# Opening of an eight-core network kernel: last pair of x in two transfers, logits read from PSUM without a bias, parts of 512 elements, projection as four products of 32 columns

## Chip, cores and metric

The kernel runs on one Trainium2 chip, the same program on all 8 cores, each with its own image of the batch as the output. The metric is the device time of the slowest core in microseconds. TensorE is written PE below, VectorE DVE, ScalarE ACT, GpSimd POOL; SyncE (SP) issues the transfers.

## What is computed

x is 8 x 64 x 32 x 32. Four residual layers follow each other, each on a group normalisation of x (32 groups of 2 channels):

```python
x = x + _L0_conv_ref(_gn(x), ...)   # local attention, 3 x 3 window, 8 heads
x = x + _L1_conv_ref(_gn(x), ...)   # whitening and channel gate
x = x + _L2_conv_ref(_gn(x), ...)   # state space scan along the pixels
x = x + _L3_conv_ref(_gn(x), ...)   # two small convolutions
```

The change lies mostly in L0, whose reference is, in short:

```python
kv = jnp.einsum('cd,bdxy->bcxy', w_kv, x)
k, v = (kv[:, :DIM_HEAD], kv[:, DIM_HEAD:])
sim = jnp.einsum('hld,bdxy->bhlxy', queries * scale, k)
sim_u = _unfold(sim, mask_value, H, W) + rel_pos_bias     # 9 neighbours
attn = jax.nn.softmax(sim_u, axis=3)
out = jnp.einsum('bhljxy,bdjxy->blhdxy', attn, _unfold(v, 0.0, H, W))
out = jnp.einsum('oc,blcxy->bloxy', w_out, out.reshape(...))
```

One query per head is learned and constant, so the logits are a product of x with 8 vectors. The normalisation's scale is folded into the weights. Its shift adds to the logits a number that depends only on image and head, and to the values a number that depends on image and channel.

## The kernel before

All five engines have their own instruction list, written out by hand; semaphores order them. x lies as 128 partitions (2 images x 64 channels) by 4 pairs by 1024 pixels.

**First normalisation.** SP loads the four pairs of x, 512 KB each, and then the constants (L375 to L381). PE runs one 512-column product on each pair as it lands (`warm_pe`, L389) and some products whose results are not used (`fill`, L394). DVE takes the statistics of each half pair (`bn_stats`, L415, L416), merges them when all are there (`bn_aggr`, L311), makes the mean square (L313 to L315), and PE averages over the group (`gn_pe`, L363). DVE (`gn_var_dve`) and ACT (`gn_act`) make the scale `ga` and DVE the shift `gb` (L325). The weights of the logits (`simWs`, L430) and of the values (`vWs`, L432) are scaled by `ga`.

**Logits.** L810 makes the shift of the logits in PSUM, L821 the logits, for 17 rows of each half of the image. ACT (L727) and DVE (L941) copy them to `simp` with the shift added, DVE takes the maximum (L946), ACT the exponential `es` (L768), PE turns it strip by strip (L858) and ACT copies it to `eT` (L772).

**Values.** `values(half, q)` (L829) makes 512 pixels of two pairs as two products of 64 columns, ACT copies them to `vcm` with the shift (`evac_values`, L733), PE turns ten strips of them in parts of 4, 4 and 2 (`values_turned`, L840), and ACT copies each part to `vT` (`evac_turned`, L740).

**Attention loop.** A strip is two rows of pixels; `ue` is a strip's values weighted by `es` for 8 heads, in two halves of heads `hh`. DVE makes strips 1 and 0 (L986), POOL the strips 3, 5, 7, 8, 9, 11, 13, 15 (L696), ACT and DMA shift copies to the strips between (L755, L749, L1815). PE makes the denominators (L869), copied by ACT (L777). Then come 16 units i, block i // 2 and half of heads i % 2. For each, PE's `conv(i)` sums the weighted values with the position taps (L889, 8 products of 32 columns, four at a time side by side), DVE divides (`normal`, L958) and turns (`turn`, L968), with a reciprocal (L981) for every second unit, and PE projects (`project`, L908, 2 products of 64 columns side by side). PE's list is `conv(i + 1)`, `project(i - 1)`, `conv(i + 2)` and so on; `conv(i)` waits for `on_ready` of unit i - 3, and `turn(i)` for the projection of unit i - 2. The sums go back into x by way of ACT and POOL, or DVE (L975). The statistics of the second normalisation follow inside and right behind the loop on DVE (L1005, L1015, L1020, and L311 to L325 a second time).

L1, L2 and L3 follow; in L2 a scan on DVE takes most of the time. They get other semaphore names from the change and the same instructions.

## Time and profile before

| | us |
|---|---|
| median of 3 runs | 198.43 (197.76 to 199.19) |
| the profiled execution, its own time | 197.51 |
| its span on the slowest core (core 4) | 195.7 |
| spans of the 8 cores | 193.5 to 195.7 |
| busy PE / DVE / ACT / POOL | 163.9 / 149.4 / 101.6 / 88.1 |

The span is the time from a core's first to its last instruction; the execution's time has 1.8 us more around it. The busy time of PE counts a product from its start to its modelled end, so products that run side by side or stand in line are not told apart by it. The timeline gives for each group of instructions its start, its duration from the first start to the last end, and in brackets the idle time of the engine before it with what released it. A product in f32 stands there as two records (two passes over its columns), so `x16` at L889 is one unit's 8 products. PEld is the loading of weights. All numbers are of core 4.

### The profile page before, as it was taken

The numbers are of one execution on the slowest core, as the hardware profiler recorded it, in microseconds if no ns is written. First come the engines' busy times: TensorE is split into PE (matmuls) and PEld (weight loads), VectorE is DVE, ScalarE is ACT, GpSimd is POOL, SyncE is SP. The second block draws the span as 40 slices with busy tenths as digits, with TensorE's granted clock in tenths as the row PEclk, the third lists the DMA queues.
The fourth block names the chain that finished last, engine by engine and source line by source line (L and its number), as shares of the span: only waits on it lengthen the run. The fifth ranks groups of instructions, "written<-read, shape, count | busy, mean of one in ns | idle before, by whom it ended". The sixth has DMA issues, their size and how long they took to land. (4 is left out here: it accounts for less than half of the span.)

```text
span 195.7 us, 2885 instructions; the slowest of 8 cores (193.5 to 195.7 us)
## 1 busy us (share of the span) xinstructions
PE 163.9 (84%) x1085; PEld 78.6 (40%) x1089; DVE 149.4 (76%) x234; ACT 101.6 (52%) x165; POOL 88.1 (45%) x59
## 2 busy tenths in 40 slices
PE   0889996999999979989999979867465576999992
PEld 0255542222122114676366432643242334437480
DVE  0578299699999999957633699999999999953700
ACT  2003877689844163342056898875755746604110
POOL 2000019999999209602005604776757667500000
PEclk9999999999999999999999999999999999999998
DMA  5992001710555000000120024000000000000002
GB/s 154 251 313 92 0 0 27 164 30 0 111 107 107 3 0 0 3 0 2 11 100 0 0 51 98 17 0 0 0 0 0 0 3 2 0 0 0 0 0 57
DMA packets 2894, 8.33 MB, mean 43 GB/s; under 512 B 512, under 2 KB 1024, under 8 KB 2560
## 3 DMA queue, kind: packets, MB, share of 16 engines
q1 hardware_dynamic: 2720, 8.01, 16.3%
q8 instruction: 9, 0.15, 0.3%
q10 hardware_dynamic: 160, 0.13, 0.3%
q14 instruction: 5, 0.04, 0.1%
HBM read 4.47 MB, written 0.26 MB: 24 GB/s over the span
## 5 line engine op out<-in xcount | busy, mean ns | idle before, releaser
L1716 POOL TENSOR_TENSOR hc<-hS,cs 128x1024 f32<-128x1024 f32 (+1 forms) x17 | 35.6, 2097 | 23.0 <-ACT cs L1638 10.5
L696 POOL TENSOR_TENSOR ue<-eT,vT 128x1024 f32<-128x1024 f32 x16 | 31.1, 1984 | 27.0 <-DVE ue L986 27.0
L1706 DVE TENSOR_TENSOR_SCAN hS<-da,PS 128x1024 f32<-128x1024 f32 x16 | 36.6, 2286 | 1.5
L889 PE MATMUL PS<-ue,taps 128*32 128x512 f32 x256 | 30.8, 598 | 3.2 <-issue 3.2
L1513 PE MATMUL PS<-cst,hc 128*128 128x128 f32 x104 | 14.2, 278 | 15.5 <-POOL hc L1716 15.5
L1638 ACT ACTIVATE cs<-PS 128x1024 f32<-128x1024 f32 x15 | 15.4, 1024 | 14.4 <-PE PS L1507 14.4
L958 DVE TENSOR_TENSOR on<-PS,rdT 128x1024 f32<-128x1024 f32 x16 | 19.4, 1215 | 2.6 <-issue 1.3
L968 DVE STREAM_TRANSPOSE oTs<-on 128x1024 f32<-128x1024 f32 x16 | 19.9, 1245 | 0.5
L1513 PEld LDWEIGHTS PS<-cst,hc 128*128 128x128 f32 x104 | 11.2, 140 | 21.4 <-POOL hc L1716 21.4
L1698 DVE TENSOR_TENSOR PS<-dtu,PS 128x1024 f32<-128x1024 f32 x16 | 19.3, 1208 | 0.0
L1631 ACT ACTIVATE da<-dt,An 128x1024 f32<-128x1024 f32 x16 | 18.3, 1142 | 0.0
L889 PEld LDWEIGHTS PS<-ue,taps 128*32 128x32 f32 x256 | 6.9, 109 | 23.9 <-issue 23.1
L908 PE MATMUL PS<-oTs,pa 128*64 128x512 f32 x60 | 16.2, 618 | 0.0
L749 ACT ACTIVATE ue<-ue 64x1024 f32<-64x1024 f32 x12 | 12.5, 1054 | 3.5 <-POOL ue L696 3.3
L389 PE MATMUL PS<-x 128*128 128x512 f32 x8 | 6.3, 874 | 6.3 <-DMA x<-in_x 6.3
L399 PE MATMUL PS<-sel 128*128 128x512 bf16 x40 | 10.1, 379 | 0.3 <-issue 0.2
L703 POOL TENSOR_TENSOR x<-x,ad 128x512 f32<-128x512 f32 x5 | 6.4, 1297 | 8.4 <-ACT ad L763 8.4
L1507 PE MATMUL PS<-stack,sel 96*128 96x512 bf16 x30 | 8.9, 379 | 0.0
L415 DVE BATCH_NORM_STATS2 st<-x 128x6 f32<-128x512 f32 x4 | 2.8, 694 | 7.6 <-DMA x<-in_x 7.5
L368 ACT ACTIVATE gv<-gv,cst 128x4 f32<-128x4 f32 x2 | 0.6, 297 | 14.7 <-DVE gv L321 14.7
L539 ACT ACTIVATE xT<-PS 128x512 f32<-128x512 f32 x8 | 4.5, 594 | 6.8 <-PE PS L532 6.8
L1492 PE MATMUL PS<-stack,sel 96*128 96x512 bf16 x26 | 7.8, 383 | 0.0
(315 smaller groups left out, 278.0 us busy)
## 6 DMA issues: line engine op xcount, KB each, us to landing
ue<-ue SPq DMA_DIRECT2D x5, 512.0 KB, 4.2
x<-in_x SPq DMA_DIRECT2D x4, 512.0 KB, 7.6
cst<-in_consts SPq DMA_DIRECT2D x1, 512.0 KB, 10.8
rope<-in_rope SPq DMA_DIRECT2D x1, 512.0 KB, 4.3
pb<-in_pack_b SPq DMA_DIRECT2D x1, 414.0 KB, 10.3
sel<-in_select SPq DMA_DIRECT2D x1, 288.0 KB, 11.0
taps<-in_band SPq DMA_DIRECT2D x1, 256.0 KB, 9.4
stack<-xhi SPq DMA_DIRECT2D x4, 64.0 KB, 2.0
```

The costliest lines, as they stand in the source:

```text
L696: G.tensor_tensor(*weighted(s, hh), ALU.mult).then_inc(u_pool, 1)
L749: S.activation(ue[64:128, s % U_RING, heads, :], ue[0:64, (s + 1) % U_RING, heads, :], ACT.Copy).then_inc(u_up, 1)
L889: ins = E.matmul(PS[32 * c:32 * c + 32, bank + r, :], taps[:, hh * HH + c, r, :], ue[:, at:at + 2, hh * HH + c, :], start=True, stop=True, ...
L908: ins = E.matmul(PS[64 * b2:64 * b2 + 64, BK_O + blk % 2, :], A["woT"].rearrange("p (a o) -> p a o", a=2)[:, hh, :], o4[:, :, b2, :, :], s ...
L958: V.tensor_tensor(on[:, i % ON_RING, :, :, :].rearrange("p x b d -> p (x b) d"), PS[:, BK_CV[i % CV_RING]:BK_CV[i % CV_RING] + 2, :].rearr ...
L968: V.transpose(oTs[:, i % ON_RING, :, :, :].rearrange("p (e r) b w -> p r e (b w)", r=2), on[:, i % ON_RING, :, :, :].rearrange("p (r e) b ...
L1513: ins = E.matmul(PS[:, BK_Y + i // 4, (i % 4) * P:(i % 4 + 1) * P], a[:, i * P:(i + 1) * P], K["ident"], is_transpose=True, start=(first a ...
L1631: S.activation(da[:, n % RING, :], dt[:, :], ACT.Exp, scale=An[:, n:n + 1]).then_inc(da_done, 1)
L1638: S.activation(cs[:, n % CS_RING, :], banks(BK_Y if n == 0 else BK_C), ACT.Copy).then_inc(cs_ready, 1)
L1698: V.tensor_tensor(banks(b_bank(n)), dtu[:, :], banks(b_bank(n)), ALU.mult).then_inc(bu_done, 1)
L1706: V.tensor_tensor_scan(hS[:, n % RING, :], da[:, n % RING, :], banks(b_bank(n)), 0.0, ALU.mult, ALU.add).then_inc(scan_done, 1)
L1716: G.tensor_tensor(hc[:, n % HC_RING, a], hS[:, n % RING, a], cs[:, n % CS_RING, a], ALU.mult).then_inc(hc_done, 1)
```

## The change

It has five parts.

1. The last pair of x is loaded in two transfers of 256 KB. Each pair's statistics are merged as soon as they are there, with a link (a wait for the instruction before) ahead of the merge. The mean square is one multiplication, `msq`; PE averages with two products instead of one. `fill(6)` is gone. This form of the mean square is used for the second normalisation too.
2. The logits get no shift. Their products L810 and the copies to `simp` are gone. DVE takes the maximum from PSUM, ACT the exponential from PSUM in two instructions of 64 partitions, into `es`, whose border POOL sets to 0. `simWs` is made ahead of `gb`.
3. The first half of the values is copied to `vcm` by DVE instead of ACT. The second half is computed behind the denominators.
4. The turned values come in parts of 2, 2, 4 and 2 strips; the first two parts alternate with the two parts of `es`, each 512 elements to copy.
5. The projection is four products of 32 columns, each at its own quarter of the array, instead of two of 64.

The core of the first part:

```diff
-
-            for g in range(PAIRS):
-                ins = V.bn_aggr(mv[:, g, :], st[:, g, 0:parts, :])
-            dve_link(eng, ins)
-            V.tensor_copy(pk[:, :, 0], mv[:, :, 0])
-            dve_link(eng, V.tensor_tensor(pk[:, :, 1], mv[:, :, 0], mv[:, :, 0], ALU.mult))
-            V.tensor_tensor(pk[:, :, 1], pk[:, :, 1], mv[:, :, 1], ALU.add).then_inc(gn_sums, 1)
+        def gn_sums_dve(eng):
+
+            V.tensor_tensor(msq[:, :], mv[:, :, 0], mv[:, :, 0], ALU.mult).then_inc(gn_sums, 1)
+
+        def averages(k):
+
+            return PS[:, 7, 0:8].rearrange("p (g s) -> p g s", s=2)[:, :, k]
 
         def gn_var_dve(eng, i):
             eng.wait_ge(gn_avg, i + 1)
-            dve_link(eng, V.tensor_copy(gm[:, :, :], PS[:, 7, 0:8].rearrange("p (g s) -> p g s", s=2)))
-            dve_link(eng, V.tensor_tensor(gt[:, :], gm[:, :, 0], gm[:, :, 0], ALU.mult))
-            V.tensor_tensor(gv[:, :], gm[:, :, 1], gt[:, :], ALU.subtract).then_inc(gn_var, 1)
+            dve_link(eng, V.tensor_copy(gm[:, :], averages(0)))
+            dve_link(eng, V.tensor_tensor(gt[:, :], gm[:, :], gm[:, :], ALU.mult))
+            V.tensor_tensor(gv[:, :], averages(1), gt[:, :], ALU.subtract).then_inc(gn_var, 1)
 
         def gn_shift_dve(eng, i):
             eng.wait_ge(gn_rstd, i + 1)
-            ins = V.scalar_tensor_tensor(gb[:, :], gm[:, :, 0], -1.0, ga[:, :], ALU.mult, ALU.mult)
-            ins.then_inc(gb_ready, 1)
-            eng.wait_ge(gb_ready, i + 1)
+            V.scalar_tensor_tensor(gb[:, :], gm[:, :], -1.0, ga[:, :], ALU.mult, ALU.mult).then_inc(gb_ready, 1)
...
-            E.matmul(PS[:, 7, 0:8], K["gnavg"], pk[:, :, :], start=True, stop=True).then_inc(gn_avg, 1)
+            E.matmul(PS[:, 7, 0:8], K["gnavg"], mv[:, :, :], start=True, stop=False, skip_group_check=True)
+            E.matmul(averages(1), K["gnavg"], msq[:, :], start=False, stop=True, skip_group_check=True).then_inc(gn_avg, 1)
...
-            for g in range(PAIRS):
+            for g in range(PAIRS - 1):
                 eng.dma_start(x[:, g, :], xv[:, g, :]).then_inc(load_x[g], 16)
+            for i in range(2):
+                px = slice(i * HALF, (i + 1) * HALF)
+                eng.dma_start(x[:, PAIRS - 1, px], xv[:, PAIRS - 1, px]).then_inc(load_x[PAIRS - 1 + i], 16)
...
-            fill(6)
...
                 V.bn_stats(st[:, g, 0, :], x[:, g, 0:HALF])
-                ins = V.bn_stats(st[:, g, 1, :], x[:, g, HALF:T])
+                if g == PAIRS - 1:
+                    eng.wait_ge(load_x[PAIRS], 16)
+                dve_link(eng, V.bn_stats(st[:, g, 1, :], x[:, g, HALF:T]))
+                ins = V.bn_aggr(mv[:, g, :], st[:, g, 0:2, :])
             dve_link(eng, ins)
-            gn_sums_dve(eng, 0, 2)
+            gn_sums_dve(eng)
...
-            gn_shift_dve(eng, 0)
+            eng.wait_ge(gn_rstd, 1)
             V.tensor_tensor(simWs[:, :, :], simW[:, :, :], ga[:, :].unsqueeze(2).broadcast_to([P, PAIRS, 64]),
                             ALU.mult).then_inc(ws_ready, 1)
+            gn_shift_dve(eng, 0)
             V.tensor_tensor(vWs[:, :, :], vW[:, :, :].rearrange("p b d -> p (b d)").unsqueeze(1)
                             .broadcast_to([P, PAIRS, 2 * DH]),
                             ga[:, :].unsqueeze(2).broadcast_to([P, PAIRS, 2 * DH]), ALU.mult).then_inc(ws_ready, 1)
-            eng.wait_ge(bias_ps, 1)
-            V.tensor_copy(bias0[:, 0:1], PS[:, 3, 0:1]).then_inc(bias0_ready, 1)
```

Logits, values and ACT's list:

```diff
-        BK_V = (0, 2, 7)
+        BK_V = (0, 1, 2, 7)
+        V_PARTS = (slice(0, 2), slice(2, 4), slice(4, 8), slice(8, 10))
...
-            eng.wait_ge(vT_ready, TURNED.index(s) // 4 + 1)
-
-        def evac_logits(hf, plus):
-
-            r0, p = 1 - hf, slice(64 * hf, 64 * hf + 64)
-            return plus(simp[p, r0:r0 + HR - 1, :],
-                        PS[p, 0:2, :].rearrange("p k n -> p (k n)")[:, 0:(HR - 1) * W].rearrange("p (r w) -> p r w", w=W),
-                        bias0[p, 0:1])
+            eng.wait_ge(vT_ready, 1 + sum(TURNED.index(s) >= part.stop for part in V_PARTS))
+
+        def logits(p):
+
+            return PS[p, 0:2, :].rearrange("p k n -> p (k n)")[:, 0:(HR - 1) * W]
 
         def l0_pool(eng):
-            pool_link(eng, G.memset(simp[:, :, :], NEG))
...
-            eng.wait_ge(pads0, 1)
-            eng.wait_ge(bias0_ready, 1)
-            eng.wait_ge(sim_ps, 3)
-            evac_logits(0, lambda dst, a, bias: S.activation(dst, a, ACT.Identity, bias=bias)).then_inc(sim_ready, 1)
-            eng.wait_ge(bias0_ready, 2)
             eng.wait_ge(pads0, 2)
...
-            for q in range(QUADS):
-                evac_values(0, q)
+            eng.wait_ge(pads0, 1)
             eng.wait_ge(smax_ready, 1)
-            S.activation(es[:, :, :], simp[:, :, :], ACT.Exp, bias=smax[:, 0:1]).then_inc(es_ready, 1)
-            evac_turned(0)
+            for hf in range(2):
+                p = slice(64 * hf, 64 * hf + 64)
+                S.activation(es[p, 1 - hf:HR - hf, :].rearrange("p r w -> p (r w)"), logits(p), ACT.Exp,
+                             bias=smax[p, 0:1]).then_inc(es_ready, 1)
             for k in range(2):
                 eng.wait_ge(eT_ps, k + 1)
                 S.activation(eT[:, :, 4 * k:4 * k + 4, :, :].rearrange("p f k b h -> p k f (b h)"),
                              PS[:, 6 + k, :].rearrange("p (k f n) -> p k f n", k=4, f=2), ACT.Copy).then_inc(eT_ready, 1)
-            for q in range(QUADS):
-                evac_values(1, q)
+                evac_turned(k)
             eng.wait_ge(den_ps, 1)
             S.activation(rdT[:, :, :, :, :, :].rearrange("p h f k x b -> p (h f k x b)"), PS[:, BK_O, :],
                          ACT.Copy).then_inc(den_ready, 1)
+            evac_values(1, 0)
             copied_low(0)
+            evac_values(1, 1)
+            evac_turned(2)
             copied_low(1)
-            evac_turned(1)
-            evac_turned(2)
+            evac_turned(3)
```

PE's list ahead of the loop:

```diff
+        def wo_part(hh, c):
+
+            return A["woT"].rearrange("p (a o) -> p a o", a=2)[:, hh, 32 * (c % 2):32 * (c % 2) + 32]
+
...
-            eng.wait_ge(gb_ready, 1)
-
-            for i in range(2):
-                for hf in range(2):
-                    for q in range(QUADS):
-                        g, r0 = 2 * q + i, 64 * hf + 32 * q
-                        ins = E.matmul(PS[r0:r0 + 32, 3, 0:1], simW[:, g, 32 * q:32 * q + 32], gb[:, g:g + 1],
-                                       start=(i == 0), stop=(i == 1), tile_position=(0, r0))
-            ins.then_inc(bias_ps, 1)
...
-                eng.wait_ge(v_ready, 2 if k == 0 else 4)
-                eng.wait_ge(sim_ready, 2)
-                for i, s in enumerate(TURNED[4 * k:4 * k + 4]):
+                if k < 2:
+                    eng.wait_ge(v0_ready, 2)
+                else:
+                    eng.wait_ge(v_ready, 2)
+                for i, s in enumerate(TURNED[V_PARTS[k]]):
...
+            eng.wait_ge(gb_ready, 1)
...
-            eng.wait_ge(bias0_ready, 2)
-            values(1, 0)
-            values_turned(0)
-            for _ in range(3):
-                E.matmul(PS[:, 6, 0:P], x[:, 0, 0:P], x[:, 0, 0:P], start=True, stop=True)
-            eng.wait_ge(es_ready, 1)
+            eng.wait_ge(es_ready, 2)
             for k in range(HS):
                 ins = E.transpose(PS[:, 6 + k // 4, (k % 4) * P:(k % 4 + 1) * P], es[:, 2 * k:2 * k + IN_ROWS, :], K["ident"])
                 if k % 4 == 3:
                     ins.then_inc(eT_ps, 1)
-            values(1, 1)
+                    values_turned(k // 4)
```

The loop, and DVE's part ahead of it:

```diff
-                    eng.wait_ge(v_ready, 2)
+                    eng.wait_ge(v0_ready, 2)
                 else:
-                    eng.wait_ge(vT_ready, i)
+                    eng.wait_ge(vT_ready, i + 1)
...
-                for b2 in range(2):
-                    ins = E.matmul(PS[64 * b2:64 * b2 + 64, BK_O + blk % 2, :], A["woT"].rearrange("p (a o) -> p a o", a=2)[:, hh, :],
-                                   o4[:, :, b2, :, :], start=(hh == 0), stop=(hh == 1))
+                for c in range(4):
+                    ins = E.matmul(PS[32 * c:32 * c + 32, BK_O + blk % 2, :], wo_part(hh, c), o4[:, :, c // 2, :, :],
+                                   start=(hh == 0), stop=(hh == 1), tile_position=(0, 32 * c))
                 ins.then_inc(wo_ps, 1)
+            eng.wait_ge(bias0_ready, 1)
+            values(1, 0)
             conv(0)
-            values_turned(1)
+            values(1, 1)
+            values_turned(2)
             for i in range(UNITS):
                 if i + 1 < UNITS:
                     conv(i + 1)
                     if i == 0:
-                        values_turned(2)
+                        values_turned(3)
...
-            eng.wait_ge(pads0, 1)
             eng.wait_ge(sim_ps, 4)
-            evac_logits(1, lambda dst, a, bias: V.tensor_scalar(dst, a, bias, None, ALU.add)).then_inc(sim_ready, 1)
-            eng.wait_ge(bias_ps, 2)
-            V.tensor_copy(bias0[:, 1:], PS[:, 2, 0:QUADS]).then_inc(bias0_ready, 1)
-            eng.wait_ge(sim_ready, 2)
-
-            dve_link(eng, V.tensor_reduce(smax[:, :], simp[:, :, :].rearrange("p r w -> p (r w)"), axis=AXX, op=ALU.max))
+            dve_link(eng, V.tensor_reduce(smax[:, :], logits(slice(0, P)), axis=AXX, op=ALU.max))
             V.tensor_scalar(smax[:, :], smax[:, :], -1.0, HEADROOM, ALU.mult, ALU.add).then_inc(smax_ready, 1)
+            eng.wait_ge(bias_ps, 1)
+            dve_link(eng, V.tensor_copy(bias0[:, :], PS[:, 2, 0:QUADS]))
+            eng.sem_inc(bias0_ready, 1)
+            for q in range(QUADS):
+                eng.wait_ge(v_ps, q + 1)
+                V.tensor_scalar(vcm[:, q, 1:1 + H // 2, :].rearrange("p r w -> p (r w)"), PS[:, 4 + q, :],
+                                bias0[:, q:q + 1], None, ALU.add).then_inc(v0_ready, 1)
...
-            gn_sums_dve(eng, 1, 3)
+            for g in range(PAIRS):
+                ins = V.bn_aggr(mv[:, g, :], st[:, g, 0:3, :])
+            dve_link(eng, ins)
+            gn_sums_dve(eng)
             V.tensor_tensor(ms[:, :], mv[:, :, 0], shift[:, :], ALU.add)
             gn_var_dve(eng, 1)
             gn_shift_dve(eng, 1)
+            eng.wait_ge(gb_ready, 2)
```

In the semaphores of L2 (`lc_ps`, `lsq_ready`, `lv_ps`, `lr_ready`, `mix_ready`, `pjb_ps`) two are merged into one with higher counts; no instruction moves there.

PE's list before, from the values to the loop. L829 are the value products, L840 the turned values, L858 the turned exponentials, L869 the denominators, L889 a unit of convolution, L908 a projection; L855 are products without use:

```order
L829 MATMUL PS<-x,vWs 64x512 x6
L840 MATMUL PS<-cst,vcm 128x128 x8
L855 MATMUL PS<-x 128x128 x3
L858 MATMUL PS<-cst,es 128x128 x8
L829 MATMUL PS<-x,vWs 64x512 x2
L869 MATMUL PS<-eT,taps 32x8x16 x16
L889 MATMUL PS<-ue,taps 32x512 x8
L840 MATMUL PS<-cst,vcm 128x128 x8
L889 MATMUL PS<-ue,taps 32x512 x8
L840 MATMUL PS<-cst,vcm 128x128 x4
L889 MATMUL PS<-ue,taps 32x512 x8
L908 MATMUL PS<-oTs,pa 64x512 x2
```

The same place of the change, where L820 are the value products, L833 the turned values, L847 the turned exponentials, L858 the denominators, L878 a unit of convolution and L897 a projection:

```order
L820 MATMUL PS<-x,vWs 64x512 x4
L847 MATMUL PS<-cst,es 128x128 x4
L833 MATMUL PS<-cst,vcm 128x128 x4
L847 MATMUL PS<-cst,es 128x128 x4
L833 MATMUL PS<-cst,vcm 128x128 x4
L858 MATMUL PS<-eT,taps 32x8x16 x16
L820 MATMUL PS<-x,vWs 64x512 x2
L878 MATMUL PS<-ue,taps 32x512 x8
L820 MATMUL PS<-x,vWs 64x512 x2
L833 MATMUL PS<-cst,vcm 128x128 x8
L878 MATMUL PS<-ue,taps 32x512 x8
L833 MATMUL PS<-cst,vcm 128x128 x4
```

The four value products of the image's second half now stand behind the denominators, two ahead of the first unit of convolution and two behind it. The eight turned values that stood between the first and the second unit still stand there, now with two of those value products ahead of them.

ACT's list before, at the same place (L733 values to `vcm`, L740 turned values, L772 turned exponentials, L777 denominators, L755 the copies that fill strip 2's lower half, L749 a strip's upper half):

```order
L727 ACTIVATE simp<-PS,bias 64x544
L733 ACTIVATE vcm<-PS,bias 128x512 x2
L768 ACTIVATE es<-simp,smax 128x576
L740 ACTIVATE vT<-PS 128x1024
L772 ACTIVATE eT<-PS 128x4x2x64 x2
L733 ACTIVATE vcm<-PS,bias 128x512 x2
L777 ACTIVATE rdT<-PS 128x512
L755 ACTIVATE ue<-ue 64x1024 x2
L740 ACTIVATE vT<-PS 128x1024
L740 ACTIVATE vT<-PS 128x512
L749 ACTIVATE ue<-ue 64x1024 x3
```

And of the change (L763 exponentials, L767 turned exponentials, L734 turned values, L771 denominators, L727 values, L749 and L743 the copies):

```order
L763 ACTIVATE es<-PS,smax 64x544 x2
L767 ACTIVATE eT<-PS 128x4x2x64
L734 ACTIVATE vT<-PS 128x512
L767 ACTIVATE eT<-PS 128x4x2x64
L734 ACTIVATE vT<-PS 128x512
L771 ACTIVATE rdT<-PS 128x512
L727 ACTIVATE vcm<-PS,bias 128x512
L749 ACTIVATE ue<-ue 64x1024
L727 ACTIVATE vcm<-PS,bias 128x512
L734 ACTIVATE vT<-PS 128x1024
L749 ACTIVATE ue<-ue 64x1024
L734 ACTIVATE vT<-PS 128x512
```

The copies of the second half of the values moved from ahead of the denominators to behind them, one of them between the two copies of strip 2's lower half; the part of 1024 turned values stands ahead of the second of these.

## Rows read from the trace of the kernel before

**Rows 1.** First lines of the page: span, and busy time of each engine.

```profile
span 195.7 us, 2885 instructions; the slowest of 8 cores (193.5 to 195.7 us)
PE 163.9 (84%) x1085; PEld 78.6 (40%) x1089; DVE 149.4 (76%) x234; ACT 101.6 (52%) x165; POOL 88.1 (45%) x59
```

**Rows 2.** Stages: length; busy PE, PEld, DVE, ACT, POOL; clock, DMA share, GB/s.

```profile
33.70:54.80 21.10, 21.02 (x152) 4.77 (x156) 18.62 (x19) 17.88 (x49) 21.10 (x13) 1.00 0.36 77
54.80:78.00 23.20, 21.81 (x166) 5.88 (x159) 22.60 (x29) 9.77 (x13) 14.76 (x12) 1.00 0.22 46
```

**Rows 3.** Waits of VectorE from 35 to 60 us: total, times, longest.

```profile
DVE on L958 <- PE PS L889: 1.1, 4, 0.4
```

**Rows 4.** Timeline of the first normalisation: start, duration, engine, line [idle before].

```profile
5.54 2.07 PE L389 MATMUL PS<-x 128*128 128x512 f32 x2 [5.54 <-DMA x<-in_x]
11.46 1.13 PE L389 MATMUL PS<-x 128*128 128x512 f32 x2 [0.21 <-DMA x<-in_x]
...
12.77 0.42 DVE L311 BATCH_NORM_AGGREGATE mv<-st 128x2 f32<-128x12 f32 x4
...
13.49 0.16 DVE L315 TENSOR_TENSOR pk<-pk,mv 128x4 f32<-128x4 f32 x1
...
13.80 0.36 PE L363 MATMUL PS<-pk,cst 128*128 128x8 f32 x2
...
15.52 0.16 DVE L325 SCALAR_TENSOR_TENSOR gb<-gm,ga 128x4 f32<-128x4 f32 x1
15.72 0.43 DVE L430 TENSOR_TENSOR simWs<-simW,ga 128x256 f32<-128x256 f32 x1
...
16.20 2.05 PE L821 MATMUL PS<-x,simWs 128*32 128x32 f32 x32
```

**Rows 5.** Timeline from the logits to the denominators.

```profile
18.41 0.79 DVE L941 TENSOR_SCALAR simp<-PS,bias 64x544 f32<-64x544 f32 x1 [0.47 <-PE PS L821]
...
19.42 0.75 DVE L946 TENSOR_REDUCE smax<-simp 128x1 f32<-128x576 f32 x1
19.62 1.46 ACT L733 ACTIVATE vcm<-PS,bias 128x512 f32<-128x512 f32 x2 [0.54 <-PE PS L829]
...
20.98 0.77 ACT L768 ACTIVATE es<-simp,smax 128x576 f32<-128x576 f32 x1
...
23.38 1.09 ACT L772 ACTIVATE eT<-PS 128x512 f32<-128x512 f32 x2
...
24.01 4.63 DVE L986 TENSOR_TENSOR ue<-eT,vT 128x1024 f32<-128x1024 f32 x4 [3.64 <-ACT eT L772]
...
24.72 2.06 PE L869 MATMUL PS<-eT,taps 128*32 128x128 f32 x32
```

**Rows 6.** Timeline of the first three convolutions, units 0, 1 and 2.

```profile
26.57 1.92 PE L889 MATMUL PS<-ue,taps 128*32 128x512 f32 x16
...
28.42 1.10 PE L840 MATMUL PS<-cst,vcm 128*128 128x128 f32 x8
...
29.45 1.92 PE L889 MATMUL PS<-ue,taps 128*32 128x512 f32 x16
...
32.62 2.00 ACT L749 ACTIVATE ue<-ue 64x1024 f32<-64x1024 f32 x2
```

**Rows 7.** The same timeline, later window: one period of the attention loop.

```profile
33.78 1.92 PE L889 MATMUL PS<-ue,taps 128*32 128x512 f32 x16 [1.81 <-issue]
...
35.63 1.08 PE L908 MATMUL PS<-oTs,pa 128*64 128x512 f32 x4
...
35.81 1.22 DVE L958 TENSOR_TENSOR on<-PS,rdT 128x1024 f32<-128x1024 f32 x1 [1.26 <-issue]
36.64 1.92 PE L889 MATMUL PS<-ue,taps 128*32 128x512 f32 x16
...
38.49 1.08 PE L908 MATMUL PS<-oTs,pa 128*64 128x512 f32 x4
38.69 1.23 DVE L958 TENSOR_TENSOR on<-PS,rdT 128x1024 f32<-128x1024 f32 x1 [0.37 <-PE PS L889]
```

80 lines of the change are left out of this document (38 added, 42 removed).

## The prediction, made before the changed kernel was run

> **What bounds the kernel now.** I read the page first. The fullest engine by its busy time is PE, then DVE [rows 1], but that is a mean over stages with different limits, and PE's busy time counts waiting products. So the second view is the table by stage [rows 2]. From 33.7 to 54.8 us DVE works 18.62 of 21.10 us and POOL all the time. From 54.8 to 78.0 us DVE works 22.60 of 23.20 us. DVE thus sets the pace in the second half of the attention loop. The third view says what it waits for in the first half: from 35 to 60 us four waits for PE's convolution (L889), 1.1 us in all [rows 3]. The timeline gives PE's period there: `project` starts at 35.63 and again at 38.49, so a unit takes 2.86 us, of which the convolution has 1.85 (36.64 to 38.49) and the projection 1.01 (35.63 to 36.64) [rows 7]. Ahead of the loop each engine waits for another in turn: maximum, exponential, turned strips, first weighted strips (DVE idle 3.64 us ahead of L986 [rows 5]), the first convolutions, the copies of strip 2. Everything behind the loop hangs on DVE's last units. The question is therefore how much earlier DVE leaves the loop.
>
> **Statistics.** DVE's last merge starts at 12.77, and L315 ends at 13.49 + 0.16 = 13.65 [rows 4]. After the change three merges are made while DVE waits for x or between two pairs, at most 0.2 us of it on the path. Behind the last statistics come a link, one merge and one multiplication: 12.77 + 0.12 + 0.17 + 0.03 + 0.16 = 13.25, so 0.4 us earlier. The second average on PE costs between 0.1 and the 0.36 us of L363 [rows 4]; I take 0.2, as their loads overlap. `fill(6)` no longer stands ahead of it, 0.1. `simWs` goes ahead of `gb`: L325 starts 0.20 before L430 [rows 4]. The split of the last transfer gives nothing on this core, since DVE reached the last pair as it landed; on a core that waits for it, up to half a transfer. Sum: the logits start at 16.20 - 0.5 = 15.7 and end at 17.75.
>
> **Logits.** No copy to `simp` (0.79 [rows 5]). The maximum over 544 columns in PSUM is not in this trace; bounds are 0.75 (576 columns from SBUF) and 0.79 (a pass of 544 from PSUM) [rows 5]. It runs from 17.9 to 18.65, its sign change to 18.85. Each of two exponentials costs between 0.65 and 0.77, the price of the old one over 576 columns [rows 5]; I take 0.7 each, so `es` is there at 20.25 instead of 20.98 + 0.77 = 21.75. Meanwhile DVE copies the values, 0.73 us each by ACT's two in 1.46 [rows 5]; the second is done at about 20.7, and the turned values need it just then. If it is later, everything moves by as much. ACT then has four copies of 512 elements, each about 0.54 (two in 1.09 [rows 5]), from 20.95: `vT` part 0 is there at 22.1, `eT` part 1 at 22.6. So DVE starts L986 at 22.1 instead of 24.01, **1.9 us earlier**, and PE the denominators at 22.65 instead of 24.72, 2.05 us earlier [rows 5].
>
> **Where that gain goes.** PE's list ahead of the second convolution has got longer. Denominators to first convolution took 26.57 - 24.72, about 1.8 us [rows 5, 6]. Now a value product pair of 64 columns stands between them (1.01 by the projection, which has its form [rows 7]): convolution 0 starts at 22.65 + 1.8 + 1.05 = 25.5 and ends at 27.35. Then come the other value pair, 1.08 to its end [rows 7], ACT's copy of it, 0.73 [rows 5], for which PE has nothing to do, and the eight turned values, 1.03 (28.42 to 29.45 [rows 6]). Convolution 1 starts at 27.35 + 1.08 + 0.05 + 0.73 + 0.05 + 1.03 = 30.3 instead of 29.45: **0.85 us later**. Behind it nothing is changed: four turned values, ACT's part of 512, its copy of strip 3 into strip 2 (before at 32.62), convolution 2 (before at 33.78 [rows 6, 7]). ACT's other new work, 1024 turned values and the second `copied_low`, ends at about 32.4, ahead of that. So convolution 2 is late too, at 34.6, and `normal(2)` moves from 35.81 to 36.65. POOL starts 1.9 us earlier, as it waits only for L986; its strips are then never late, and it stands a little for ring space.
>
> **The loop.** A pass of a 32-column group of four takes 0.43: the convolution's four passes would be 1.72, measured 1.85; the projection's two 0.86, measured 1.01 [rows 7]. So 0.13 and 0.15 us go each time PE passes between 32 and 64 columns. Four products of 32 columns fill the same two passes, so they gain nothing in columns, but the passage is gone: the period falls between 2.86 (no gain) and 2.58 (all of it); I take 2.58, as two passes of one convolution follow without a gap. The Trainium skill (TensorEngine Tiling (Array Packing), Key Properties) says that changing the tiling mode drains the engine; with that rule the whole gap goes and the forecast stands, without it the first rival's time holds. That is worth only what DVE waits. The first wait, 0.37 [rows 7], shrinks to near 0.05, so `normal(3)` starts at 39.2 instead of 38.69; the other three, 0.75 together [rows 3, 7], go. At `normal(9)` DVE is 0.5 - 0.75 = 0.25 us early. From there DVE has no gap [rows 2] and is carried by its own work: 16 divisions, 16 turns, sums and statistics, all unchanged. The cover of the POOL, ACT and DMA copies holds, since POOL is ahead. Second normalisation: two tiny DVE operations less (0.27), one product more (0.2): 0.05. The merged semaphores of L2 cost nothing.
>
> **Sum.** -0.25 - 0.05 = -0.3 us on 197.51, the profiled execution's own time: 197.2. The median of the runs is 0.9 above that execution, so the forecast is 198.43 - 0.3 = **198.1 us**. What this kernel's measurement can tell from no change is about 1%, 2 us; this is no change.
>
> **Rivals.**
> *The passage is not saved* (the four products take 1.01 or more, because four streams read the strided `oTs`). Then DVE's waits stay, and the 0.85 us of convolution 1 go through to the end: 198.43 + 0.85 - 0.05 = 199.2. For it: no row shows 32-column products on this operand. Against it: passes of the convolution follow at 0.43. 22%.
> *The opening's gain is kept.* If ACT's copy and the turned values cost convolution 1 nothing, convolution 2 would be 1.9 us early, and with DVE's 1.1 us the end 3.0 us: 195.4. Against it: conv(1) stands behind `values_turned(2)` in PE's list, and this waits for ACT's second copy. 7%.
> *PE's clock falls* (the slower side). At L389 the first product took 2.07 us and the last, when PE had worked for some six microseconds, 1.13 [rows 4]: the first is the level of 1.2 GHz, the second that of 2.4. The change takes nine small products without use away, and PE is idle from about 12.2 to 13.25. If the clock falls before the logits, they take 4.1 instead of 2.05 us, and the values, 1.7, double as well; the loop then starts 2 to 3.7 us later, and the end is at 200 to 202, 201 the middle. It decides from the point where the logits take more than 3 us. Against it: 1.81 us of idle ahead of the third convolution left it at 1.92 us, like the others [rows 6, 7]. The skill (TensorE: Matmul & The Clock Gate, Why this matters for your kernels) warns that idle gaps between bursts bring the engine back to half its clock; by that rule alone this rival is stronger than I make it. 9%.
>
> **Chances.** The forecast's case 62%, the rivals 22, 7 and 9%. The likeliest case with the passage rival lies in 197.4 to 199.4. The runs before spread from 0.7 below to 0.8 above their median; with that, and half of the kept-gain rival, the low end is 196.4, and the high end 199.9. Beyond are the rest of both outer rivals, 2 in 10 at most. Faster by over 1% (under 196.4): 9%, from the kept gain and what I overlooked. Slower by over 1% (over 200.4): 10%. Within: 81%.
>
> **What would show it.** Logits starting near 15.7 and taking 2.05 us; L986's products at 22.1; an idle PE of some 0.8 us ahead of the eight turned values; convolution 1 at 30.3, later than before; units of 2.6 us or DVE without waits for PE behind `normal(3)`; DVE 0.3 us early at the last unit. Wrong is the step on convolution 1 if it starts before 29.5, that on the projection if PE's unit stays at 2.86 while DVE waits, and the claim on DVE if it shows gaps behind unit 9.

## The result and the profile after

The changed kernel takes **200.63 us** in the median of 5 runs (200.06 to 214.44), the kernel before beside it 198.63 (197.76 to 200.84, 5 runs): ratio 1.0101, 95% interval 1.0065 to 1.0136. It is slower by 1%, 2.0 us, where 0.3 us less had been forecast. The profiled execution took 200.4 us. Ratios, mean cores and shares leave out executions in which one die ran slow (the one of 214.44 us here) and those over 1.5% above the kernel's fastest, which drops some that lost time to the very falls of the clock described below; medians leave out none.

The spans of the eight cores, with the mean granted clock of PE, say where to look first:

```profile
core 0: 198.3 us, clock 0.974
...
core 4: 194.4 us, clock 1.000
core 5: 193.5 us, clock 0.997
...
core 7: 197.7 us, clock 0.983
```

The core that was the slowest in the kernel before, core 4, was 195.7 us long there and is 194.4 now: on it the change is a gain, though in part for another reason (see below the table). The longest span is that of core 0, and it has the lowest clock. The two cores got their first statistics at nearly the same time (5.55 and 5.61 us), so their timelines can be laid side by side. First core 4, whose clock stayed; each row answers to one of [rows 4 to 7]:

```profile
15.28 2.05 PE L812 MATMUL PS<-x,simWs 128*32 128x32 f32 x32
...
17.43 0.72 DVE L931 TENSOR_REDUCE smax<-PS 128x1 f32<-128x544 f32 x1 [0.38 <-PE PS L812]
...
18.63 1.61 DVE L938 TENSOR_SCALAR vcm<-PS,bias 128x512 f32<-128x512 f32 x2 [0.22 <-PE PS L820]
...
21.84 4.63 DVE L978 TENSOR_TENSOR ue<-eT,vT 128x1024 f32<-128x1024 f32 x4 [1.61 <-ACT vT L734]
...
22.28 2.06 PE L858 MATMUL PS<-eT,taps 128*32 128x128 f32 x32 [0.35 <-ACT eT L767]
...
29.00 1.10 PE L833 MATMUL PS<-cst,vcm 128*128 128x128 f32 x8 [0.79 <-ACT vcm L727]
30.03 1.92 PE L878 MATMUL PS<-ue,taps 128*32 128x512 f32 x16
...
34.36 1.92 PE L878 MATMUL PS<-ue,taps 128*32 128x512 f32 x16 [1.81 <-POOL ue L695]
...
36.07 1.07 PE L897 MATMUL PS<-oTs,pa 128*32 128x512 f32 x8
36.40 1.22 DVE L950 TENSOR_TENSOR on<-PS,rdT 128x1024 f32<-128x1024 f32 x1 [1.37 <-issue]
36.93 1.93 PE L878 MATMUL PS<-ue,taps 128*32 128x512 f32 x16
38.65 1.07 PE L897 MATMUL PS<-oTs,pa 128*32 128x512 f32 x8
38.97 1.22 DVE L950 TENSOR_TENSOR on<-PS,rdT 128x1024 f32<-128x1024 f32 x1
```

The wait of 0.79 us, in which PE has nothing to do, stands ahead of the eight turned values, convolution 1 is later than before (30.03 against 29.45), and the unit's period is 38.65 - 36.07 = 2.58 us. Now the same stretch of core 0, from convolution 1 on:

```profile
29.79 1.92 PE L878 MATMUL PS<-ue,taps 128*32 128x512 f32 x16
...
34.12 3.59 PE L878 MATMUL PS<-ue,taps 128*32 128x512 f32 x16 [1.81 <-POOL ue L695]
...
37.81 1.23 DVE L950 TENSOR_TENSOR on<-PS,rdT 128x1024 f32<-128x1024 f32 x1 [3.02 <-issue]
...
40.42 1.22 DVE L950 TENSOR_TENSOR on<-PS,rdT 128x1024 f32<-128x1024 f32 x1
```

Core 0 is 0.24 us ahead at both convolutions, and convolution 2 then takes 3.59 instead of 1.92 us. The window from 34 to 38 us shows why (length, PE busy, clock, DMA share, GB/s), on core 0 and then on core 4:

```profile
34.00:38.00 4.00, 3.88 (x23) 0.57 0.63 131
...
34.00:38.00 4.00, 3.64 (x36) 1.00 0.63 131
```

The granted clock is 0.57 on core 0: most of this stretch it is at 1.2 GHz instead of 2.4. The same comes a second time, at convolution 15, the last. Three timelines of the stretch ahead of it: core 4 of the kernel before, core 4 of the changed one, core 0 of the changed one.

```profile
68.14 1.92 PE L889 MATMUL PS<-ue,taps 128*32 128x512 f32 x16
...
69.99 1.08 PE L908 MATMUL PS<-oTs,pa 128*64 128x512 f32 x4
72.46 1.92 PE L889 MATMUL PS<-ue,taps 128*32 128x512 f32 x16 [1.39 <-issue]
```

```profile
65.45 1.90 PE L878 MATMUL PS<-ue,taps 128*32 128x512 f32 x16
67.96 1.07 PE L897 MATMUL PS<-oTs,pa 128*32 128x512 f32 x8 [0.60 <-DVE oTs L960]
...
71.64 1.92 PE L878 MATMUL PS<-ue,taps 128*32 128x512 f32 x16 [2.62 <-issue]
```

```profile
69.42 1.06 PE L897 MATMUL PS<-oTs,pa 128*32 128x512 f32 x8 [0.61 <-DVE oTs L960]
...
73.10 3.64 PE L878 MATMUL PS<-ue,taps 128*32 128x512 f32 x16 [2.62 <-issue]
...
76.49 1.96 PE L897 MATMUL PS<-oTs,pa 128*32 128x512 f32 x8
76.86 1.23 DVE L950 TENSOR_TENSOR on<-PS,rdT 128x1024 f32<-128x1024 f32 x1 [0.89 <-PE PS L878]
```

A quicker PE has nothing more to do, so it waits more: 2.62 us ahead of convolution 15 instead of 1.39, and 0.60 us ahead of the projection before that. Core 4 keeps its clock through it, core 0 doesn't. Of the eight cores, three fell at 34 to 38 us (0, 2, 7) and six at 70 to 78 us (all but 4 and 5). The timelines of the three, in us:

| | before, core 4 | forecast | after, core 4 | after, core 0 |
|---|---|---|---|---|
| last statistics of x start on DVE | 12.06 | | 11.60 | 11.37 |
| logits start | 16.20 | 15.7 | 15.28 | 15.05 |
| weighted strips on DVE | 24.01 | 22.1 | 21.84 | 21.61 |
| denominators | 24.72 | 22.65 | 22.28 | 22.05 |
| convolution 1 | 29.45 | 30.3 | 30.03 | 29.79 |
| convolution 2 | 33.78 | 34.6 | 34.36 | 34.12 |
| normal(3) | 38.69 | 39.2 | 38.97 | 40.42 |
| normal(9) | 55.87 | 55.6 | 55.09 | 56.55 |
| normal(15) | 75.25 | | 74.44 | 76.86 |
| averages of the second normalisation | 83.69 | | 82.85 | 86.74 |
| end of DVE | 192.50 | 192.2 | 191.74 | 195.61 |

Core 4 ends 0.8 us earlier, but the change made only 0.3 us of that. The third pair of x had landed sooner in this execution, and DVE began the last statistics 0.46 us earlier. DVE of core 4 in the kernel before, then in the changed one:

```profile
10.11 0.69 DVE L415 BATCH_NORM_STATS2 st<-x 128x6 f32<-128x512 f32 x1 [0.97 <-DMA x<-in_x]
...
12.06 0.68 DVE L416 BATCH_NORM_STATS2 st<-x 128x6 f32<-128x512 f32 x1
```

```profile
9.65 0.64 DVE L415 BATCH_NORM_STATS2 st<-x 128x6 f32<-128x512 f32 x1
...
11.60 0.68 DVE L418 BATCH_NORM_STATS2 st<-x 128x6 f32<-128x512 f32 x1
```

From there to the end of DVE it is 192.50 - 12.06 = 180.44 us before and 191.74 - 11.60 = 180.14 after. Below, "from the last statistics" means this length; it leaves out when x arrives.

Core 0 was 0.24 us ahead of core 4 and ended 3.87 behind it: 1.69 us were lost from convolution 2 to `normal(3)`, and 2.42 from `normal(13)` to the averages (16.24 against 13.82 us). Both stretches hold a fall of PE's clock. Elsewhere the two timelines agree: from `normal(3)` to `normal(13)` 30.08 and 30.06 us, from the averages to DVE's end 108.87 and 108.89.

### The profile page after: what moved, and what is told of

Its sections match the earlier page's. It is cut to its first block and busy times, and to the rows that moved or that the text cites. A ratio compares the mean times of both kernels' runs of the same rounds, so it can differ in the third digit from the quotient of the medians.

```text
span 198.3 us, 2949 instructions; the slowest of 8 cores (193.5 to 198.3 us)
## 1 busy us (share of the span) xinstructions
PE 164.1 (83%) x1123; PEld 81.1 (41%) x1123; DVE 149.4 (75%) x230; ACT 100.2 (51%) x164; POOL 88.2 (44%) x59
## 5 line engine op out<-in xcount | busy, mean ns | idle before, releaser
L878 PE MATMUL PS<-ue,taps 128*32 128x512 f32 x256 | 34.2, 650 | 4.4 <-issue 2.6
L878 PEld LDWEIGHTS PS<-ue,taps 128*32 128x32 f32 x256 | 9.7, 115 | 23.3 <-issue 23.3
L897 PE MATMUL PS<-oTs,pa 128*32 128x512 f32 x120 | 17.0, 629 | 0.6 <-DVE oTs L960 0.6
L743 ACT ACTIVATE ue<-ue 64x1024 f32<-64x1024 f32 x12 | 12.3, 1052 | 3.1 <-POOL ue L695 2.9
L400 PE MATMUL PS<-sel 128*128 128x512 bf16 x43 | 10.6, 379 | 0.0
L897 PEld LDWEIGHTS PS<-oTs,pa 128*32 128x32 f32 x120 | 4.6, 118 | 10.5 <-issue 7.5
```

Source lines behind the costliest of these rows:

```text
L400: E.matmul(PS[:, bank, :], sel[:, 0, :], sel[:, 0:HALF // P, :], start=True, stop=True)
L878: ins = E.matmul(PS[32 * c:32 * c + 32, bank + r, :], taps[:, hh * HH + c, r, :], ue[:, at:at + 2, hh * HH + c, :], start=True, stop=True, ...
L897: ins = E.matmul(PS[32 * c:32 * c + 32, BK_O + blk % 2, :], wo_part(hh, c), o4[:, :, c // 2, :, :], start=(hh == 0), stop=(hh == 1), tile_ ...
```

## The experiments

**The theory:** the steps are right as long as PE's clock holds. The change lengthens the idle stretches of PE ahead of convolution 2 (0.79 us more, ahead of the turned values) and ahead of convolution 15 (2.62 instead of 1.39), and there PE's clock falls. **The rivals:** the lower clock goes with the lost time and does not cause it; the opening or the projection costs more than was worked out even at full clock.

A table of the changed kernel and the twelve kernels of the experiments first. Each is compared with the kernel before run beside it, so times of different sets are best compared by their ratios. "Fell at" counts the cores of the profiled execution whose clock fell in the opening (10 to 18 us), at convolution 2, at convolution 15. "Core" is the mean span over all cores of all runs compared, "fell" the share of those with a mean clock under 0.995. The kernel before had 195.54, 195.57 and 195.69 us and 9, 9 and 16% in the three sets of runs.

| kernel | median | ratio to before, interval | fell at | core | fell |
|---|---|---|---|---|---|
| changed | 200.63 | 1.0101 (1.0065 to 1.0136) | 0, 3, 6 | 196.09 | 90% |
| fill_all | 198.21 | 0.9957 (0.9934 to 0.9980) | 1, 0, 0 | 194.61 | 6% |
| fill_15 | 198.38 | 0.9955 (0.9931 to 0.9979) | 0, 3, 0 | 194.91 | 20% |
| proj2 | 200.01 | 1.0047 (1.0023 to 1.0071) | 1, 1, 0 | 196.22 | 16% |
| before_proj4 | 199.36 | 1.0004 (0.9982 to 1.0026) | 0, 0, 6 | 195.39 | 83% |
| fill_2 | 199.97 | 1.0015 (0.9982 to 1.0047) | 0, 0, 7 | 196.06 | 89% |
| fill_all_open | 198.92 | 0.9991 (0.9961 to 1.0022) | 0, 0, 0 | 195.30 | 0% |
| reorder | 197.57 | 0.9889 (0.9854 to 0.9925) | 1, 0, 5 | 193.43 | 67% |
| reorder_fill_open | 197.36 | 0.9893 (0.9851 to 0.9935) | 0, 0, 0 | 193.77 | 0% |
| reorder_15 | 195.64 | 0.9805 (0.9751 to 0.9859) | 0, 0, 0 | 192.46 | 4% |
| reorder_15_open3 | 196.41 | 0.9819 (0.9767 to 0.9872) | 0, 0, 0 | 192.63 | 3% |
| before_proj4_15 | 197.59 | 0.9882 (0.9830 to 0.9934) | 1, 0, 0 | 194.38 | 12% |
| before_nofill6 | 199.80 | 0.9991 (0.9957 to 1.0026) | 1, 3, 0 | 195.56 | 36% |

### The idle stretches filled: fill_all, fill_15, fill_2

An unused product of 303 columns takes 0.58 us. Four of them (2.31 us) fit into the stretch ahead of convolution 15, three ahead of convolution 2, one ahead of the turned values:

```diff
+        def idle(n, bank):
+            for _ in range(n):
+                E.matmul(PS[:, bank, 0:FIRST_CONST], K["ident"], cst[:, 0:FIRST_CONST], start=True, stop=True)
...
         def conv(i):
...
+                idle({2: 3, 15: 4}.get(i, 0), bank)
                 for e in range(2):
                     u_made(eng, 2 * blk + e, hh)
...
+            eng.wait_ge(vT_ready, 2)
+            idle(1, 0)
             values_turned(2)
```

fill_15 has only the four, fill_2 only the three.

> The changed kernel with eight more products on TensorE whose results are not used: one ahead of the eight turned values, three ahead of convolution 2 and four ahead of convolution 15, each 303 columns (about 0.5 us), in time in which TensorE waits anyway. Theory 1: the loss comes from TensorE's clock, which falls to the lower level where the engine stands idle for longer than before (ahead of convolution 2 and of convolution 15); then every core shows a granted clock of 1.00 up to the stores, no convolution takes over 2.0 us, and the time is 0.8 us below before, about 197.8 us. Theory 2: the clock falls for another reason (a limit of the die, the denser products of the loop) or does not matter; then the falls stay and the time stays near 200.6 us.

> The changed kernel with only the four unused products ahead of convolution 15. Theory 1: the falls at 70 to 78 us are gone on all cores, those at 34 to 38 us stay on two to four cores, and the time lies between before and after, 198.8 to 199.8 us. Theory 2: falls at 70 us stay, near 200.6 us.

> The changed kernel with three unused products of 303 columns ahead of convolution 2 only. Theory (two separate falls, each with its own idle stretch): no core falls at 34 to 38 us, most fall at 70 to 78 us, time 199.2, between the changed kernel (200.0 in its profile) and the kernel with both filled (198.2). Rival (the 0.79 us idle stretch ahead of the turned values is what counts at 34): two or three cores still fall there and the time is that of the changed kernel.

PE of core 4 in the kernel with all of them, then of core 3 in the one with those ahead of convolution 2 only:

```profile
31.85 0.66 PE L838 MATMUL PS<-cst,vcm 128*128 128x128 f32 x4
32.34 1.70 PE L405 MATMUL PS<-cst 128*128 128x303 f32 x6
34.27 1.92 PE L884 MATMUL PS<-ue,taps 128*32 128x512 f32 x16 [0.24 <-ACT ue L748]
```

```profile
68.73 1.06 PE L903 MATMUL PS<-oTs,pa 128*32 128x512 f32 x8 [0.61 <-DVE oTs L966]
72.42 3.21 PE L884 MATMUL PS<-ue,taps 128*32 128x512 f32 x16 [2.62 <-issue]
```

A convolution whose stretch is filled starts when it did, and takes 1.92 us; the one that is not filled loses its clock in most cores. Work that computes nothing takes 2.4 us (200.63 to 198.21; the ratio goes from 1.0101 to 0.9957) off the kernel, and it changes nothing else than what PE does while it waits. So the clock is a cause and not a companion. The two falls are separate, each with its own stretch: filling one leaves the other. The one at convolution 15 is the dearer: a fill there alone gives as much as all, a fill at convolution 2 alone leaves 89% of the cores with a fall and the time 1.8 us above fill_all. fill_15 leaves the falls at convolution 2 in three cores, and its mean core is 0.3 us longer for it; its 198.38 is below the 198.8 to 199.8 expected. fill_all came out 0.4 above its 197.8, and one of its cores fell in the opening, which had not been expected. fill_2 came out at 199.97, 0.8 above what was expected; in its profile seven cores fell at convolution 15 instead of six.

### One part alone: proj2 and before_proj4

proj2 is the changed kernel with the two products of 64 columns back, so it has the opening alone; before_proj4 is the kernel before with the four products of 32 columns; its diff (proj2 has it the other way round):

```diff
-                for b2 in range(2):
-                    ins = E.matmul(PS[64 * b2:64 * b2 + 64, BK_O + blk % 2, :], A["woT"].rearrange("p (a o) -> p a o", a=2)[:, hh, :],
-                                   o4[:, :, b2, :, :], start=(hh == 0), stop=(hh == 1))
+                for c in range(4):
+                    ins = E.matmul(PS[32 * c:32 * c + 32, BK_O + blk % 2, :], wo_part(hh, c), o4[:, :, c // 2, :, :],
+                                   start=(hh == 0), stop=(hh == 1), tile_position=(0, 32 * c))
```

> The changed kernel with the projection as two products of 64 columns again, all else of the change kept. Theory 1: a unit of TensorE is 2.86 us again, its wait ahead of convolution 15 is back near 1.4 us and the clock does not fall there; it still falls ahead of convolution 2 on some cores, whose wait of 1.81 us follows another of 0.79. VectorE's waits for convolutions come back (1.1 us), so 199.2 us without a fall and up to 200.8 with one. Theory 2, the rival that the projection itself is what costs: the time falls clearly below 199 us.

> The kernel before with the projection as four products of 32 columns and nothing else. Theory 1: a unit of TensorE takes 2.58 us, VectorE is 1.1 us earlier at unit 9, TensorE stands idle for about 2.6 us ahead of convolution 15 instead of 1.4, and the clock falls there on most cores, not ahead of convolution 2: 198.3 to 199.5 us. Theory 2: the projection has no part in the falls; 197.5 us with a granted clock of 1.00.

Core 4 of proj2, then core 1 of before_proj4:

```profile
35.99 1.08 PE L897 MATMUL PS<-oTs,pa 128*64 128x512 f32 x4
37.00 1.92 PE L878 MATMUL PS<-ue,taps 128*32 128x512 f32 x16
38.85 1.08 PE L897 MATMUL PS<-oTs,pa 128*64 128x512 f32 x4
```

```profile
72.30 3.64 PE L893 MATMUL PS<-ue,taps 128*32 128x512 f32 x16 [2.62 <-issue]
75.69 1.96 PE L912 MATMUL PS<-oTs,pa 128*32 128x512 f32 x8
```

With 64 columns the period is 38.85 - 35.99 = 2.86 again, and nobody falls at convolution 15. With 32 columns the idle stretch there is 2.62 us in the kernel before too, and six cores fall. So that fall belongs to the projection: from `normal(3)` to `normal(9)` it saves 1.06 us (16.12 instead of 17.18), and the clock takes it back. The opening alone costs 0.7 us in the mean core (196.22 against 195.54) and 0.5% in the ratio. proj2's 200.01 lies between the 199.2 expected without a fall and the 200.8 with one; in its profile one core fell at convolution 2 and one in the opening. The two parts add up: 0.68 - 0.15 = 0.53 us of the mean core, and the changed kernel has 196.09 - 195.54 = 0.55. That the slowest core lost 2.0 us is because it is the one on which both falls meet: in each of the five executions compared the slowest core has a mean clock of 0.974, as core 0 has in the profile.

Cores without a fall, and with nothing else late in the opening, show what each part is worth at full clock, from the last statistics: 180.44 us before, 181.52 in proj2 (core 3), 179.08 in before_proj4 (core 7). The opening costs 1.08 us and the projection saves 1.36; together they make the 0.3 us of the changed kernel.

### The projection with its clock held: before_proj4_15

before_proj4 with the four unused products ahead of convolution 15:

```diff
+                idle({15: 4}.get(i, 0), bank)
                 for e in range(2):
                     u_made(eng, 2 * blk + e, hh)
```

> The kernel before with the attention projection as four products of 32 columns, and four unused products of 303 columns ahead of convolution 15. Theory (the projection's part saves 1.06 us of the loop, and the fall of the clock at 70 to 78 us takes it back): no core falls at 70, the end of VectorE about 185.7 behind the first statistics on every core (186.8 before, 188.2 to 189.4 on cores that fell with this projection alone), time 0.6 to 1.0 below the kernel before. Rival (VectorE's own chain takes the loop's 1.06 us back even at full clock): within 0.2 us of the kernel before.

```profile
67.63 2.31 PE L404 MATMUL PS<-cst 128*128 128x303 f32 x8
70.28 1.92 PE L899 MATMUL PS<-ue,taps 128*32 128x512 f32 x16 [0.34 <-ACT ue L754]
```

PE's 2.62 us are now 2.31 of products and 0.34 of waiting, which ends with ACT's copy of a strip: this is what convolution 15 waits for. The mean core gains 1.31 us (195.69 to 194.38), and the traces show 1.37: DVE's end stands 179.07 us behind the last statistics on cores 0, 4 and 7, 180.44 before. Of that, 1.06 us lie between `normal(3)` and `normal(9)`. The medians differ by 2.1 us, more than the 0.6 to 1.0 expected. The rest is not told apart from the spread between the eight cores' loads of x and the falls of the kernel before (16% of its cores). That kernel was not run with unused products of its own ahead of convolution 15, so how much of the ratio, 0.9882, is the projection's alone stays open; with that reserve it is worth about 0.7 to 1.7% where PE's clock is kept, and nothing where it isn't. One core (2) fell in the opening although `fill(6)` is there, behind 1.66 us of waiting for the last pair of x.

### What fell in the opening: fill_all_open, before_nofill6

The change had taken `fill(6)` from the head of the first normalisation. On core 7 of fill_all, PE stood idle for 1.26 us ahead of the averages, and the logits took 3.65 us:

```profile
13.07 0.36 PE L360 MATMUL PS<-mv,cst 128*128 128x8 f32 x2 [1.26 <-DVE msq L310]
...
15.49 3.65 PE L817 MATMUL PS<-x,simWs 128*32 128x32 f32 x32
```

fill_all_open puts the line back into fill_all, before_nofill6 takes it out of the kernel before:

```diff
         def gn0_pe(eng):
+            fill(6)
             eng.wait_ge(load_c, 16)
```

> The changed kernel with the unused products ahead of the turned values, of convolution 2 and of convolution 15, and with the six unused products of 128 columns put back at the head of the first normalisation on TensorE (the change had removed them). Theory (the opening's fall comes from the idle stretch those six filled): no core falls below 0.99 of the full clock anywhere ahead of 78 us, the first normalisation's sums and the logits stand where the changed kernel has them, and the time is 197.9 (0.8 below the kernel before, as in the undisturbed cores of the changed kernel). Rival (the fall in the opening has nothing to do with them): one core in eight falls at 14 to 18 us again and ends about 2 us behind the others, 198.2 as without them.

> The kernel before with the six unused products at the head of the first normalisation taken out, nothing else. Theory (they bridge the stretch between the last warming product and the averages): on one core in eight or more the idle stretch ahead of the averages passes 1.2 us and its clock is at half during the logits at 15 to 19 us, which take 3.7 instead of 2.05 us; the other cores have their averages 0 to 2 us earlier, the more the later their x came. Time within 0.5 us of the kernel before. Rival (the statistics end late enough in the kernel before for no idle stretch): no fall in any core, and up to 0.5 us faster.

With the line no core falls in any run compared (6% to 0%), and still the mean core is 0.7 us longer than in fill_all and the median rises by 0.7. The timeline of its core 0, where x came late, shows the price:

```profile
10.11 3.78 PE L390 MATMUL PS<-x 128*128 128x512 f32 x4 [1.15 <-DMA x<-in_x]
13.69 1.57 PE L395 MATMUL PS<-x 128*128 128x128 f32 x12
15.09 0.29 PE L360 MATMUL PS<-mv,cst 128*128 128x8 f32 x2
```

DVE's squares are there at 13.05 + 0.16 = 13.21, but PE works through the last warming products and then 1.57 us of unused ones, and the averages start at 15.09. What keeps the clock up when PE would wait stands in the way when x is late. The expectation (197.9) had missed this and was a full microsecond off. Taking the line out of the kernel before brings the mean core from 195.69 to 195.56 us only: cores without a fall gain 0.7 us (194.73 against 195.42), and 36% fall. Three of the profiled cores fell at convolution 2, behind a stretch of 1.81 us that is in the kernel before as well [rows 7], and one of them in the opening as well, so the expected place held for one fall in four. These are PE's rows of core 7:

```profile
32.14 0.66 PE L839 MATMUL PS<-cst,vcm 128*128 128x128 f32 x4
34.61 2.92 PE L888 MATMUL PS<-ue,taps 128*32 128x512 f32 x16 [1.81 <-issue]
```

This leaves open what makes convolution 2 fall in the changed kernel. The theory named the 0.79 us of idle PE ahead of the turned values, but before_nofill6 has no such wait, and three of its eight cores fell. All kernels in which a core fell there lack `fill(6)` (10 of the 32 cores of changed, fill_15, proj2 and before_nofill6); in the three that have it and a stretch of 1.81 us (before, before_proj4, before_proj4_15) none of 24 did. No kernel has the 0.79 us and `fill(6)` with the stretch left empty, so the two are not told apart.

### The order around convolution 1: reorder, reorder_fill_open, reorder_15, reorder_15_open3

The third group of turned values goes behind convolution 1. ACT makes both of its copies to the lower half of strip 2 ahead of its second copy of values, and its two copies to the upper half (`copied(2, ...)`) ahead of the last two parts of turned values, one each, no longer behind them:

```diff
             conv(0)
             values(1, 1)
-            values_turned(2)
             for i in range(UNITS):
...
                     if i == 0:
+                        values_turned(2)
                         values_turned(3)
...
             evac_values(1, 0)
             copied_low(0)
-            evac_values(1, 1)
-            evac_turned(2)
             copied_low(1)
+            evac_values(1, 1)
+            copied(2, 0)
+            evac_turned(2)
+            copied(2, 1)
             evac_turned(3)
             for i in range(UNITS):
                 s = 2 * (i // 2 + 1)
-                if s in COPIED:
+                if s in COPIED and s > 2:
```

reorder has nothing else. reorder_fill_open has one unused product ahead of convolution 2, four ahead of 15, and `fill(6)`; reorder_15 has the four ahead of 15 alone; reorder_15_open3 has `fill(3)` besides.

> The changed kernel with the third group of turned values moved behind convolution 1 (ScalarE's order to match), no unused product added. Theory (idle TensorE ahead of convolution 2 takes the clock): the idle stretch of 0.79 us ahead of the turned values is gone, so the fall at 34 to 38 us goes too; the one at 70 to 78 us stays in most cores, since nothing changes there: about 197.5. Rival (the fall at 34 is set by the rest of the stretch, the 1.8 us ahead of convolution 2): it stays in two or three cores: 199.

> As the run with all unused products (one ahead of convolution 2, four ahead of convolution 15, six in the first normalisation), and in addition the third group of turned values goes behind convolution 1 instead of ahead of it, with ScalarE's copies of the low strips ahead of its evacuation. Theory (the third group of turned values, with its 0.8 us of waiting for a bias evacuation, is what puts convolution 1 at 29.8 instead of 28): convolution 1 at 28.0, convolution 2 at 32.3, normal(2) at 34.4, the whole about 1.5 to 2 us shorter than the run without this move, 196.3. Rival (VectorE is the bound from normal(0) on, whatever TensorE does in between): the same time as without this move, 197.9.

> The changed kernel with the third group of turned values behind convolution 1, and four unused products of 303 columns ahead of convolution 15; nothing added ahead of convolution 2 or in the first normalisation. Theory (the two causes add up: 1.9 us of TensorE's early waiting and the clock at 70 us): no fall at 34 or at 70 us, normal(13) to normal(15) in 5.4 us on every core, the end of VectorE 185.2 us behind the first statistics (186.8 in the kernel before), time 196.5; a core that falls at 14 to 18 us ends 1.5 us later. Rival (the fall at 70 was not what the reordered kernel's slowest cores waited for): 197.5 as without the unused products.

> The same with three unused products of 128 columns at the head of the first normalisation on TensorE, half of what the kernel before has there. Theory (six of them, 1.5 us, delay the averages on cores whose last values of x come late, none of them lets the clock fall on cores whose x comes early; three do neither): no core falls at 14 to 18 us, the copy of the averages stands at most 9.3 us behind the first statistics where the transfers are not late, time 196.2, the best of all. Rival (the opening's length is set by when x arrives alone): the same time as with none, 196.5.

Core 5 of reorder_15, its slowest, whose weighted strips on DVE start at 23.07:

```profile
29.36 1.92 PE L886 MATMUL PS<-ue,taps 128*32 128x512 f32 x16
31.21 1.53 PE L840 MATMUL PS<-cst,vcm 128*128 128x128 f32 x12
33.42 1.92 PE L886 MATMUL PS<-ue,taps 128*32 128x512 f32 x16 [0.67 <-ACT vT L739]
```

Convolution 1 starts 29.36 - 23.07 = 6.29 us behind those strips, in the changed kernel 30.03 - 21.84 = 8.19; convolution 2 after 10.35 instead of 12.52. The end of DVE keeps that: 190.85 - 23.07 = 167.78 us behind the strips, against 191.74 - 21.84 = 169.90. So the rival "VectorE is the bound whatever TensorE does in between" is out: convolution 1 was where the opening's gain had gone. The idle stretch ahead of convolution 2 is 0.67 us (reorder_fill_open has its product there), and in the four profiles with this order, 32 cores, none falls there. reorder came out at the expected 197.5 with five cores still falling at convolution 15. reorder_fill_open missed its 196.3 by a microsecond, the one by which fill_all_open, from which it was counted, had been missed; against that kernel the move saves 1.6 us (198.92 to 197.36), within the 1.5 to 2 expected. Two things in it cost time: its product ahead of convolution 2 is in the way, as `normal(2)` is 4.75 us behind `normal(1)` instead of 4.05 in reorder, and `fill(6)` costs its 0.7 or so again. With neither of them and the clock held at convolution 15, **reorder_15 takes 195.64 us, about 2% less than the kernel before** (ratio 0.9805), and is the lowest of all; 196.5 had been expected. `fill(3)` gives the same within the intervals (196.2 expected, 196.41 measured), so whether it helps stays open.

## Why the prediction was wrong

**Statistics: right.** Forecast 0.5 us. The logits of core 4 start 0.92 us earlier (16.20 to 15.28), but 0.46 of that is x; from the last statistics it is 4.14 and 3.68 us, a gain of 0.46. They take 2.05 us as said. The 0.1 us for `fill(6)` holds for a core like this one; over all cores the line costs about 0.7.

**Logits to the weighted strips: right.** From the logits 6.4 us forecast, 6.56 measured. The two steps priced from neighbours: the maximum takes 0.72 (0.75 to 0.79 given), the exponentials 1.44 together (1.4). Only DVE's value copies take 0.8 each instead of 0.73.

**Where the gain goes: right.** Convolution 1 is later by 0.58 us, from the last statistics by 1.04, with 0.79 us of idle PE ahead of the turned values (forecast 0.85 and 0.8). reorder_15 shows that this was the place of the loss: moving this group, with ACT's order, gives 2.1 us.

**The loop: right for the period, undersized in worth.** 2.58 us is what was said. It gave DVE 1.06 us between `normal(3)` and `normal(9)`; the sum had 0.75. Counted from the last statistics, DVE ends 0.3 us early on the undisturbed core, as forecast. That it fits so well is in part luck: at full clock the opening costs 1.08 us, where the sum had 0.8, and the projection saves 1.36, where it had 1.1, and the two errors cancel. By this path alone the kernel would be within 1% of the one before and a little faster, as fill_all is.

**The step that failed: the clock.** The prediction took for granted that PE's clock stays up behind the opening. It weighed a fall only ahead of the logits, at 9%, and set against it that "1.81 us of idle ahead of the third convolution left it at 1.92 us". That row was read as a margin; it was an outcome. before_nofill6 has the very same 1.81 us and three of eight cores fell, and so did three in the changed kernel, behind 1.81 us as well. And the step on the loop costed only what PE's gain is worth to DVE, not what the gain turns into on PE: idle time, 1.23 us more of it ahead of convolution 15, where [rows 2] already showed PE busy for 21.81 us of 23.20. The granted clock shows this as the cause of the loss: 1.69 and 2.42 us on core 0, gone when unused products fill the stretches. At convolution 15 the projection alone brings the fall (before_proj4) and taking it back alone ends it (proj2); at convolution 2 it stays open which part of the new opening brings it.

The clock rival's own time, 200 to 202 us, contains the result by luck: it was worked out for a fall ahead of the logits, and there all eight profiled cores kept a clock of 1.00.

The Trainium skill (TensorE: Matmul & The Clock Gate, Why this matters for your kernels) warns against idle gaps between bursts because they bring half clock back. That they can do so the traces confirm: 3.64 instead of 1.92 us for one convolution behind 2.62 us of idle. But the gaps of which that section warns are longer than any of these, so by its rule alone none of them would have counted; the measurement decides.

**Passage not saved: wrong.** It was saved. Its price for the opening, 0.8 us, lies near what proj2 shows (0.7 in the mean core, 1.08 from the last statistics).

## What to carry to other kernels

When an edit makes an engine with a gated clock quicker, write down where its saved time becomes waiting, and read the granted clock of every core there, not only that of the slowest. A stretch that keeps its clock in one profile proves nothing about the next: count cores over several kernels. Fill the wait with unused products only where PE is certain to have nothing to do; the same products ahead of a late transfer cost what they take. Better still, move real work so that the wait is gone.
